# Router logits of a two-stage expert layer with the tokens held in the array, 16 columns streamed for each tile of tokens

## The chip, the core and the metric

The program runs on one core of a Trainium2 chip. The metric is the device time of one execution in microseconds (us). Engines are called as the profile calls them: PE (TensorE matmuls), PEld (its weight loads), DVE (VectorE), ACT (ScalarE), POOL (GpSimd) and SP (the engine that issues most DMAs).

## The reference

The tokens are 2 x 512 rows of 256 numbers, in float32. Three layers follow one another, each on a layernorm of its input and each added to it: an expert layer (half weight), a retention layer with an MLP, and the same expert layer again with the same weights. What the change touches is the router of the expert layer, cut here to its core:

```python
h = hidden_states.reshape(-1, 256)                      # 256 features of each token
shared = silu(h @ sWg) * (h @ sWu) @ sWd
router_logits = h @ gate_w.T                            # gate_w is 16 x 256
routing_weights = sigmoid(router_logits)
topk_w, topk_idx = top_k(routing_weights, 8)
topk_w = topk_w / (sum(topk_w, axis=-1) + 1e-06) * 2.5
comb = zeros((T, 16)).at[arange(T)[:, None], topk_idx].add(topk_w)
eo = einsum('eti,eih->eth', silu(g) * u, Wd)            # g, u: all 16 experts on all tokens
routed = einsum('eth,te->th', eo, comb)
return shared + routed
```

## The kernel before

**Tiles and precision.** The 1024 tokens are 8 tiles of 128 (T), in two halves of 4 (TH); a half is 512 columns. Every product of large matrices is made of three matmuls of float32r operands: each operand is split into a rounded head (`_hi`, made by ACT) and a rest (`_lo`, made by DVE or POOL), and `three` (L449) issues head by head, rest by head and head by rest. The 256 features are two chunks (k) of 128 partitions. The transposed tokens stand in `yT_hi` and `yT_lo`.

**Parts.** PE runs the first expert layer ("moe0"), the retention, the MLP (16 units `up(u)`/`down_again(u)`, L655 to L687) and the second expert layer ("moe1"). An expert layer is 18 slabs (2 shared, 16 routed), each for two halves h: `gate_up` (12 matmuls of 512 columns) and `down` (12 matmuls of 256 columns). `slabs` (L251) walks them in pairs j = 0, 1, and calls `between(1)` to `between(4)` between the first four (slab, half) steps; what an engine does there is written out by hand for each engine, in `between` for moe0 and `between_later` for moe1.

**The router.** For each half, `logits` (L565) holds the 16 gate columns of a chunk in the array and streams the half's 512 tokens: 6 matmuls, with the logits 16 partitions high and 512 wide in a bank of `ps`. ACT takes the sigmoid (`probabilities`, L915, into `probT`), PE transposes `probT` back tile by tile (`probabilities_transposed`, L577, 4 transposes of 16 columns), ACT copies the result (`keep_probabilities`, L922, into `prob`), and DVE's `combination` (L1131) picks the eight largest and writes `comb`. PE transposes `comb` (`weights_transposed`, L585), ACT copies that to `combT` and sends it to memory, from where SP loads one expert's row, broadcast over the partitions, for each slab and half.

**Where these steps stand.** There are four: (moe0, half 0) ahead of the first slab; (moe0, half 1) in `between(2)`; (moe1, half 0) inside the MLP, with the logits after `up(13)`, the transposes after `up(14)`, and ACT's two operations after unit 13's `head_down`; (moe1, half 1) in `between_later(3)` and `(4)`. Each sigmoid needs another table in ACT than Silu, Copy and Gelu around it, so a table load stands ahead of it and one behind it.

**Semaphores.** An engine works its list in order. PE waits for `probT_done` before the transposes of the probabilities, for `comb_done` before those of the weights, and for `hlo_done` and `dlo_done` (the rests of the hidden values, from DVE, and of the down weights, from POOL) before a `down`.

Of the kernel before, what the change touches and what calls it, by code (L numbers as in the profile page):

```python
# [46 lines left out]
E = 16  # L47
# [10 lines left out]
def build(nc, a):  # L58
    ctx = ExitStack()
    with ctx:  # L60
# [33 lines left out]
        gate = sb("gate", [E, D])  # L94
        gT_hi = sb("gT_hi", [P, KD, E], F32R)
        gT_lo = sb("gT_lo", [P, KD, E], F32R)
        probT = sb("probT", [E, T * P])
        prob = sb("prob", [P, T, E])
        top8 = sb("top8", [P, T, TOPK])
        rest = sb("rest", [P, T, E])  # L100
# [77 lines left out]
        yT_done, yhi_done, ylo_done = sem("yT_done"), sem("yhi_done"), sem("ylo_done")  # L178
        gT_done, ghi_done, glo_done = sem("gT_done"), sem("ghi_done"), sem("glo_done")

        logits_done, probT_done, probtr_done, prob_done = sem("logits_done"), sem("probT_done"), sem("probtr_done"), sem("prob_done")
        route, comb_done = sem("route"), sem("comb_done")
        combT_done, combT_kept = sem("combT_done"), sem("combT_kept")

# [263 lines left out]
        def _(pe):  # L448
# [116 lines left out]
            def logits(m, h):  # L565

                if (m, h) == (0, 0):
                    pe.wait_ge(glo_done, 1)
                cols = slice(h * HALF, (h + 1) * HALF)
                for k in range(KD):  # L570

                    pe.wait_ge(ylo_done, 12 * m + KD * h + k + 1)
                    last = three(ps[0:E, ACC + KD * h, :], gT_hi[:, k, :], gT_lo[:, k, :], yT_hi[:, k, cols], yT_lo[:, k, cols],
                                 k == 0, k == KD - 1)
                last.then_inc(logits_done, 1)

            def probabilities_transposed(m, h):  # L577

                pe.wait_ge(probT_done, 2 * m + h + 1)
                for t in range(TH):  # L580
                    done = nc.tensor.transpose(ps[:, ACC + KD * h + 1, t * E:(t + 1) * E],
                                               probT[:, (TH * h + t) * P:(TH * h + t + 1) * P], ident[0:E, 0:E])
                done.then_inc(probtr_done, 1)

            def weights_transposed(m, h):  # L585

# [5 lines left out]
            def moe(part):  # L592

                n0, count, m = PART[part]
                stage = 3 * m
                if m == 0:
                    transpose_first_tokens()
                    logits(m, 0)

                def between(i):  # L600
                    if i == 1:
                        probabilities_transposed(m, 0)
                        transpose_tokens(stage, 1)
                    elif i == 2:
                        logits(m, 1)
                    elif i == 3:
                        weights_transposed(m, 0)
                        probabilities_transposed(m, 1)
                    else:
                        down(n0, 0, 0, part)  # L610
                        down(n0 + 1, 1, 0, part)

                def between_later(i):

                    if i == 1:
                        weights_transposed(m, 0)
                    elif i == 2:
                        down(n0, 0, 0, part)
                        transpose_tokens(stage, 1)
                        down(n0 + 1, 1, 0, part)  # L620
                    elif i == 3:
                        logits(m, 1)
                    else:
                        probabilities_transposed(m, 1)

                slab_part(part, between if m == 0 else between_later)

# [27 lines left out]
            def mlp():  # L655


                up(0)
                out_project(T - 3)
                up(1)  # L660
                numerators(T - 1)
                out_transposed(T - 2)
                up(2)
                down_again(0)
                out_project(T - 2)
                up(3)
                down_again(1)
                out_transposed(T - 1)
                up(4)
                down_again(2)  # L670
                out_project(T - 1)
                up(5)
                down_again(3)
                up(6)
                down_again(4)
                transpose_tokens(2, 1)
                for u in range(FC - 1, MLP):
                    up(u)
                    if u == FC + 4:
                        transpose_tokens(3, 0)  # L680
                    elif u == FC + 5:
                        logits(1, 0)
                    elif u == FC + 6:
                        probabilities_transposed(1, 0)
                    down_again(u - 2)
                down_again(MLP - 2)
                down_again(MLP - 1)  # L687
# [162 lines left out]
        def _(act):  # L850
# [64 lines left out]
            def probabilities(m, h):  # L915
                act.wait_ge(logits_done, 2 * m + h + 1)
                if m > 0:
                    act.wait_ge(probtr_done, h + 1)
                nc.scalar.activation(probT[:, h * HALF:(h + 1) * HALF], ps[0:E, ACC + KD * h, :],  # L919
                                     ACT.Sigmoid).then_inc(probT_done, 1)  # L920

            def keep_probabilities(m, h):  # L922
                act.wait_ge(probtr_done, 2 * m + h + 1)
                if m > 0:
                    act.wait_ge(comb_done, h + 1)
                nc.scalar.activation(prob[:, TH * h:TH * (h + 1), :],
                                     ps[:, ACC + KD * h + 1, 0:TH * E].rearrange("p (t e) -> p t e", e=E),
                                     ACT.Copy).then_inc(prob_done, 1)

            def keep_weights(m, h):  # L930

# [8 lines left out]
            def moe(part):  # L940
                m = PART[part][2]
                if m == 0:
                    head_of_tokens(3 * m, 0)
                    probabilities(m, 0)

                def between(i):
                    if i == 1:
                        keep_probabilities(m, 0)
                        head_of_tokens(3 * m, 1)
                    elif i == 2:  # L950
                        probabilities(m, 1)
                    elif i == 3:
                        keep_weights(m, 0)
                        keep_probabilities(m, 1)
                    else:
                        attention_weights()
                        keep_weights(m, 1)

                def between_later(i):
                    if i == 1:  # L960
                        keep_weights(m, 0)
                    elif i == 2:
                        head_of_tokens(3 * m, 1)
                    elif i == 3:
                        probabilities(m, 1)
                    else:
                        keep_probabilities(m, 1)
                        keep_weights(m, 1)

                slab_part(part, between if m == 0 else between_later)  # L970
# [7 lines left out]
            def mlp_unit(u):  # L978
                n, j, q = MOE + u, u % 2, 2 * MOE + u

                def hidden_head():
                    act.wait_ge(act_done, q + 1)
                    act.wait_ge(down_done, q - 3)
                    nc.scalar.activation(hT_hi[:, j, u // 2 % 2], hid[:, j], ACT.Copy).then_inc(hhi_done, 1)

                act.wait_ge(gu_done, q + 1)
                act.wait_ge(hlo_done, q - 1)
                nc.scalar.activation(hid[:, j], ps[:, 2 * j, :], ACT.Gelu_apprx_tanh,
                                     bias=fc1_b[:, u % FC:u % FC + 1]).then_inc(act_done, 1)
                if u < MLP - 2:  # L990
                    head_gate_up(n + 2, j, "fc")
                    hidden_head()
                else:
                    hidden_head()
                    head_gate_up(n + 2, j, "moe1")
                if u == FC + 4:
                    head_of_tokens(3, 0)
                if u >= 2:
                    head_down(n, j, "fc")

            def mlp():
# [9 lines left out]
                for u in range(4, MLP):  # L1011
                    mlp_unit(u)
                    if u == FC - 2:
                        head_of_tokens(2, 1, final_w)
                    elif u == FC + 5:
                        probabilities(1, 0)
                        keep_probabilities(1, 0)

            def keep_v(t):
                act.wait_ge(vg_done, t + 1)  # L1020
# [77 lines left out]
        def _(dve):  # L1098
# [124 lines left out]
            def moe(part, ready, first_half):  # L1223
# [9 lines left out]
                def between(i):  # L1233
                    if i == 1:
                        rest_of_tokens(3 * m, 1)
                    elif i == 2:
                        combination(m, 0)
                    elif i == 4:
                        combination(m, 1)

                def between_later(i):
                    if i == 1:
                        normalise(3 * m, of_half(1), x, rstd, True)
                    elif i == 2:
                        rest_of_tokens(3 * m, 1)
                    elif i == 4:
# [399 lines left out]
```

## Time and profile before

| what | value |
|---|---|
| median of 3 runs | 466.71 us (465.95 to 466.81) |
| the profiled execution | 466.67 us |
| its span, first to last instruction | 464.9 us, granted clock 0.993 |
| PE busy | 441.9 us (95%) |
| DVE, ACT, POOL busy | 283.5, 209.6, 177.8 us |
| PE's share of the chain that ended last | 82% |

Times of rows are microseconds from the start of the span; 1.8 us of the execution lie outside it. A group of matmuls is read by the starts of its first matmul and of the next group's first: the ends are modelled and overlap.

### The profile page before, as it was taken

How to read it: one execution, taken by the hardware profiler on the slowest of the kernel's cores; microseconds unless marked ns; L12 is line 12 of the kernel's file. 1: busy time of each engine (PE TensorE's matmuls, PEld its weight loads, DVE VectorE, ACT ScalarE, POOL GpSimd, SP SyncE). 2: the span in 40 equal slices, each digit the busy share in tenths (PEclk: the TensorE clock that was granted, in tenths of full speed). 3: DMA queues.
4: the chain of work that ended last, by engine and by line, in shares of the span. 5: the costliest groups of instructions: out<-in, count | busy, mean ns of one | idle time of the engine just before them, and what ended most of it. 6: DMA issues, size and time to landing. Idle time of an engine off the chain costs nothing.

```text
span 464.9 us, 8557 instructions
## 1 busy us (share of the span) xinstructions
PE 441.9 (95%) x2800; PEld 371.6 (80%) x2800; DVE 283.5 (61%) x531; ACT 209.6 (45%) x387; POOL 177.8 (38%) x173
## 2 busy tenths in 40 slices
PE   6999999999999999999889998797999999999995
PEld 2688888888888896677678886675888888888885
DVE  5664855555565588867876775654655555555544
ACT  3684343344344323453366666535433434433421
POOL 5224622122233125678688684422222212212210
PEclk8899999999999999999999999999999999999999
DMA  8305433345643210000003232230525234234302
GB/s 249 108 28 163 118 125 109 99 133 155 209 143 95 47 45 3 1 1 2 1 1 88 73 91 72 71 90 0 177 87 147 90 90 135 91 100 133 100 7 90
DMA packets 46666, 41.47 MB, mean 89 GB/s; under 512 B 4320, under 2 KB 37360, under 8 KB 46640
## 3 DMA queue, kind: packets, MB, share of 16 engines
q1 hardware_dynamic: 46336, 40.92, 29.2%
q8 instruction: 15, 0.25, 0.2%
q10 hardware_dynamic: 304, 0.21, 0.2%
q14 instruction: 11, 0.09, 0.1%
HBM read 39.94 MB, written 1.18 MB: 88 GB/s over the span
## 4 chain that ended last, share of the span: by engine, by line
PE 82%; DVE 8%; POOL 4%; ACT 3%; issue 2%; DMA 1%; DVEq 0%; ACTq 0%; POOLq 0%
PE ps L451 26%; PE ps L453 25%; PE ps L455 25%; DVE y L1113 1%; POOL f L1547 1%; PE ps L733 1%; PE ps L476 1%; DVE stats L1103 1%; DVE hid L1175 1%; PE ps L764 1%; DVE hT_lo L1184 1%; ACT hT_hi L911 1%; DMA x<-in_x 1%; DVE yT_lo L1128 1%; ACT L919 1%
## 5 line engine op out<-in xcount | busy, mean ns | idle before, releaser
L451 PE MATMUL ps<-yT_hi,gu_hi 128*128 128x512 f32 x304 | 121.8, 401 | 0.0
L453 PE MATMUL ps<-yT_hi,gu_lo 128*128 128x512 f32 x304 | 120.7, 397 | 0.0
L455 PE MATMUL ps<-yT_lo,gu_hi 128*128 128x512 f32 x304 | 120.5, 396 | 0.0
L1184 DVE TENSOR_TENSOR hT_lo<-hid,hT_hi 128x512 fp32r<-128x512 f32 x72 | 65.7, 912 | 72.0 <-ACT hT_hi L911 72.0
L451 PE MATMUL ps<-d_hi,hT_hi 128*128 128x256 f32 x336 | 95.7, 285 | 4.5 <-POOL d_lo L1482 2.7
L453 PE MATMUL ps<-d_hi,hT_lo 128*128 128x256 f32 x336 | 95.0, 283 | 0.0
L455 PE MATMUL ps<-d_lo,hT_hi 128*128 128x256 f32 x336 | 94.9, 283 | 0.0
L1482 POOL TENSOR_TENSOR d_lo<-raw_d,d_hi 128x256 fp32r<-128x256 f32 x50 | 42.3, 847 | 118.9 <-ACT d_hi L880 118.9
L1474 POOL TENSOR_TENSOR gu_lo<-raw_gu,gu_hi 128x512 fp32r<-128x512 f32 x34 | 45.1, 1327 | 86.8 <-ACT gu_hi L874 86.6
L1172 DVE TENSOR_TENSOR sw<-sg,bc 128x512 f32<-128x512 f32 x64 | 46.4, 725 | 43.5 <-ACT sg L890 43.4
L890 ACT ACTIVATE sg<-ps 128x512 f32<-128x512 f32 x72 | 43.0, 597 | 63.3 <-PE ps L455 61.4
L451 PEld LDWEIGHTS ps<-d_hi,hT_hi 128*128 128x128 f32 x336 | 63.8, 190 | 8.7 <-POOL d_lo L1482 3.2
L455 PEld LDWEIGHTS ps<-yT_lo,gu_hi 128*128 128x128 f32 x304 | 57.5, 189 | 13.3
L453 PEld LDWEIGHTS ps<-d_hi,hT_lo 128*128 128x128 f32 x336 | 64.1, 191 | 3.2
L451 PEld LDWEIGHTS ps<-yT_hi,gu_hi 128*128 128x128 f32 x304 | 57.8, 190 | 10.6 <-issue 0.5
L453 PEld LDWEIGHTS ps<-yT_hi,gu_lo 128*128 128x128 f32 x304 | 57.8, 190 | 9.9
L455 PEld LDWEIGHTS ps<-d_lo,hT_hi 128*128 128x128 f32 x336 | 64.1, 191 | 0.0
L911 ACT ACTIVATE hT_hi<-hid 128x512 fp32r<-128x512 f32 x72 | 45.1, 627 | 30.7 <-DVE hid L1175 29.7
L880 ACT ACTIVATE d_hi<-raw_d 128x256 fp32r<-128x256 f32 x50 | 20.9, 418 | 60.4 <-PE ps L455 59.8
L1175 DVE TENSOR_TENSOR hid<-sw,ps 128x512 f32<-128x512 f32 x64 | 44.0, 688 | 5.8
L874 ACT ACTIVATE gu_hi<-raw_gu 128x512 fp32r<-128x512 f32 x34 | 21.3, 629 | 20.2 <-PE ps L455 20.1
L1547 POOL TENSOR_TENSOR f<-f_in,nhalf 128x16 f32<-128x16 f32 x8 | 23.3, 2917 | 11.1 <-DVE f_in L1371 11.1
(152 smaller groups left out, 538.3 us busy)
## 6 DMA issues: line engine op xcount, KB each, us to landing
bc<-comb_T SPq DMA_DIRECT2D x64, 256.0 KB, 3.5
raw_gu<-in_Wg SPq DMA_DIRECT2D x32, 128.0 KB, 2.8
raw_gu<-in_Wu SPq DMA_DIRECT2D x32, 128.0 KB, 2.7
raw_d<-in_Wd SPq DMA_DIRECT2D x32, 128.0 KB, 2.0
raw_gu<-in_fc_w SPq DMA_DIRECT2D x16, 128.0 KB, 2.1
raw_d<-in_fc_w SPq DMA_DIRECT2D x16, 128.0 KB, 2.2
x<-in_x SPq DMA_DIRECT2D x4, 256.0 KB, 3.6
cos_t<-in_cos_t SPq DMA_DIRECT2D x4, 256.0 KB, 3.9
```

The lines of the kernel that those rows point to most:

```text
L451: nc.tensor.matmul(dst, w_hi, m_hi, start=start, stop=False, skip_group_check=True)
L453: nc.tensor.matmul(dst, w_lo, m_hi, start=False, stop=False, skip_group_check=True)
L455: last = nc.tensor.matmul(dst, w_hi, m_lo, start=False, stop=stop, skip_group_check=True)
L874: nc.scalar.activation(gate_up_of(n, j)[0], raw_gu[:, j], ACT.Copy).then_inc(guhi_done, 1)
L890: nc.scalar.activation(sg[:, j], ps[:, j, :], ACT.Silu).then_inc(act_done, 1)
L911: nc.scalar.activation(hT_hi[:, j, hidden_slot(n, j, h, part)], hid[:, j], ACT.Copy).then_inc(hhi_done, 1)
L1172: nc.vector.tensor_tensor(sw[:, j], sg[:, j], bc[:, j, h, :], ALU.mult).then_inc(sw_done, 1)
L1175: nc.vector.tensor_tensor(hid[:, j], weighted[:, j], ps[:, 2 + j, :], ALU.mult).then_inc(hid_done, 1)
L1184: nc.vector.tensor_tensor(hT_lo[:, j, slot], hid[:, j], hT_hi[:, j, slot].bitcast(F32), ALU.subtract).then_inc(hlo_done, 1)
L1474: nc.gpsimd.tensor_tensor(lo.rearrange("p m c i -> p (m c i)"), raw_gu[:, j].rearrange("p m c i -> p (m c i)"), hi.rearrange("p m c i -> p ...
L1482: nc.gpsimd.tensor_tensor(lo, raw_d[:, j], hi.bitcast(F32), ALU.subtract).then_inc(dlo_done, 1)
L1547: nc.gpsimd.tensor_tensor(f[:], f_in[:], nhalf[:], ALU.pow).then_inc(f_done, 1)
```

## The change

`logits` now holds a tile's 128 tokens of a chunk in the array and streams the 16 gate columns: the operands of `three` change sides, and there are 4 tiles x 2 chunks x 3 = 24 matmuls of 16 columns where 6 of 512 were. The logits come out with the tokens on the partitions, so that one activation of ACT, 128 partitions by 64, takes the sigmoid and writes `prob`. `probT`, its four groups of transposes on PE and the four copies on ACT go. DVE's `combination` moves one place forward at three of its four places: from `between(2)` to `between(1)`, and twice from `between(4)` to `between(3)`. In the MLP the sigmoid stands ahead of unit 13's `head_down` on ACT, no longer behind it.

```diff
             def logits(m, h):
                 if (m, h) == (0, 0):
                     pe.wait_ge(glo_done, 1)
-                cols = slice(h * HALF, (h + 1) * HALF)
                 for k in range(KD):
                     pe.wait_ge(ylo_done, 12 * m + KD * h + k + 1)
-                    last = three(ps[0:E, ACC + KD * h, :], gT_hi[:, k, :], gT_lo[:, k, :], yT_hi[:, k, cols], yT_lo[:, k, cols],
-                                 k == 0, k == KD - 1)
+                    for t in range(TH):
+                        cols = slice((TH * h + t) * P, (TH * h + t + 1) * P)
+                        last = three(ps[:, ACC + KD * h, t * E:(t + 1) * E], yT_hi[:, k, cols], yT_lo[:, k, cols],
+                                     gT_hi[:, k, :], gT_lo[:, k, :], k == 0 and t == 0, k == KD - 1)
                 last.then_inc(logits_done, 1)
-            def probabilities_transposed(m, h):
-                pe.wait_ge(probT_done, 2 * m + h + 1)
-                for t in range(TH):
-                    done = nc.tensor.transpose(ps[:, ACC + KD * h + 1, t * E:(t + 1) * E],
-                                               probT[:, (TH * h + t) * P:(TH * h + t + 1) * P], ident[0:E, 0:E])
-                done.then_inc(probtr_done, 1)
...
             def probabilities(m, h):
                 act.wait_ge(logits_done, 2 * m + h + 1)
                 if m > 0:
-                    act.wait_ge(probtr_done, h + 1)
-                nc.scalar.activation(probT[:, h * HALF:(h + 1) * HALF], ps[0:E, ACC + KD * h, :],
-                                     ACT.Sigmoid).then_inc(probT_done, 1)
-
-            def keep_probabilities(m, h):
-                act.wait_ge(probtr_done, 2 * m + h + 1)
-                if m > 0:
                     act.wait_ge(comb_done, h + 1)
                 nc.scalar.activation(prob[:, TH * h:TH * (h + 1), :],
-                                     ps[:, ACC + KD * h + 1, 0:TH * E].rearrange("p (t e) -> p t e", e=E),
-                                     ACT.Copy).then_inc(prob_done, 1)
+                                     ps[:, ACC + KD * h, 0:TH * E].rearrange("p (t e) -> p t e", e=E),
+                                     ACT.Sigmoid).then_inc(prob_done, 1)
...
                 def between(i):
                     if i == 1:
                         rest_of_tokens(3 * m, 1)
-                    elif i == 2:
                         combination(m, 0)
-                    elif i == 4:
+                    elif i == 3:
                         combination(m, 1)
```

PE, the start of moe0, before: the six matmuls of the first logits behind the transposes of the tokens (`y`), and the first of `gate_up`.

```order
L464 MATMUL ps<-ident,y 128x128 x8
L451 MATMUL ps<-yT_hi,gT_hi 16x512
L453 MATMUL ps<-yT_hi,gT_lo 16x512
L455 MATMUL ps<-yT_lo,gT_hi 16x512
...
L451 MATMUL ps<-yT_hi,gu_hi 128x512
```

The same place on PE now; the three matmuls stand eight times ahead of `gate_up`.

```order
L463 MATMUL ps<-ident,y 128x128 x8
L450 MATMUL ps<-gT_hi,yT_hi 128x16
L452 MATMUL ps<-gT_hi,yT_lo 128x16
L454 MATMUL ps<-gT_lo,yT_hi 128x16
...
L450 MATMUL ps<-yT_hi,gu_hi 128x512
```

The name behind the comma is the operand held in the array: it was the gate (16 columns to load), and is now a tile of tokens (128 columns to load). The other three logits change in the same way.

ACT, end of the MLP, before: `hT_hi` and `d_hi` of unit 13, the router's two operations between two table loads, then unit 14.

```order
L984 ACTIVATE hT_hi<-hid 128x512
L880 ACTIVATE d_hi<-raw_d 128x256
L919 ACT_TABLE_LOAD
L919 ACTIVATE probT<-ps 16x512
L926 ACTIVATE prob<-ps 128x64
L988 ACT_TABLE_LOAD
L988 ACTIVATE hid<-ps,fc_b 128x512
```

The same place on ACT now.

```order
L960 ACTIVATE hT_hi<-hid 128x512
L905 ACT_TABLE_LOAD
L905 ACTIVATE prob<-ps 128x64
L866 ACTIVATE d_hi<-raw_d 128x256
L964 ACT_TABLE_LOAD
L964 ACTIVATE hid<-ps,fc_b 128x512
```

The sigmoid passed unit 13's `d_hi`, and one of the two operations is gone.

DVE, moe1, before: the hidden values of (slab 0, half 1) and (slab 1, half 1), then the combination of half 1.

```order
L1126 TENSOR_TENSOR yT_lo<-ps,yT_hi 128x512 x2
L1175 TENSOR_TENSOR hid<-sg,ps 128x512
L1184 TENSOR_TENSOR hT_lo<-hid,hT_hi 128x512
L1175 TENSOR_TENSOR hid<-sg,ps 128x512
L1184 TENSOR_TENSOR hT_lo<-hid,hT_hi 128x512
L1136 MAX top<-prob 128x8 x4
L1140 MATCH_REPLACE rest<-top,prob 128x16 x4
```

The same place on DVE now.

```order
L1101 TENSOR_TENSOR yT_lo<-ps,yT_hi 128x512 x2
L1150 TENSOR_TENSOR hid<-sg,ps 128x512
L1159 TENSOR_TENSOR hT_lo<-hid,hT_hi 128x512
L1111 MAX top<-prob 128x8 x4
L1115 MATCH_REPLACE rest<-top,prob 128x16 x4
L1117 TENSOR_TENSOR sel<-prob,rest 128x64
...
L1150 TENSOR_TENSOR hid<-sg,ps 128x512
```

The combination passed the `hid` and `hT_lo` of (slab 1, half 1); in moe0 it passes one such pair at each of its two places.

## Rows read from the trace of the kernel before

**Rows 1.** The page: busy us of each engine; PE's granted clock in 40 slices.

```profile
PE 441.9 (95%) x2800; PEld 371.6 (80%) x2800; DVE 283.5 (61%) x531; ACT 209.6 (45%) x387; POOL 177.8 (38%) x173
PEclk8899999999999999999999999999999999999999
```

**Rows 2.** The page: the chain that ended last, by engine.

```profile
PE 82%; DVE 8%; POOL 4%; ACT 3%; issue 2%; DMA 1%; DVEq 0%; ACTq 0%; POOLq 0%
```

**Rows 3.** Waits of PE: us in total, times, longest.

```profile
PE ps L451 <- POOL d_lo L1482: 2.7, 2, 1.7
PE ps L589 <- DVE comb L1150: 2.6, 2, 2.4
...
PE ps L581 <- ACT probT L919: 1.1, 1, 1.1
```

**Rows 4.** Stretches: length, then busy PE, PEld, DVE, ACT, POOL, then clock, DMA.

```profile
8.60:11.90 3.30, 1.38 (x4) 0.57 (x4) 2.20 (x5) 1.42 (x3) 1.15 (x1) 0.51 0.99 322
11.90:15.30 3.40, 3.37 (x8) 1.73 (x9) 2.07 (x9) 1.54 (x3) 1.09 (x2) 0.50 0.92 250
15.30:18.70 3.40, 3.40 (x20) 2.67 (x19) 2.07 (x5) 2.19 (x4) 0.91 (x2) 0.97 0.18 49
```

**Rows 5.** Timeline of PE, start of moe0: start, us, instruction.

```profile
11.93 0.59 PE L451 MATMUL ps<-yT_hi,gT_hi 128*16 128x512 f32 x1 [1.29 <-DVE yT_lo L1126]
...
14.45 0.63 PE L451 MATMUL ps<-yT_hi,gu_hi 128*128 128x512 f32 x1
...
17.79 0.42 PE L581 MATMUL ps<-ident,probT 16*128 16x16 f32 x4
18.13 1.09 PE L476 MATMUL ps<-ident,y 128*128 128x128 f32 x8
...
21.82 0.39 PE L451 MATMUL ps<-yT_hi,gT_hi 128*16 128x512 f32 x1
...
27.18 0.50 PE L451 MATMUL ps<-yT_hi,gu_hi 128*128 128x512 f32 x1
```

**Rows 6.** Timeline of weight loads, two loads behind transposes.

```profile
18.95 0.19 PEld L451 LDWEIGHTS ps<-yT_hi,gu_hi 128*128 128x128 f32 x1
19.07 0.19 PEld L453 LDWEIGHTS ps<-yT_hi,gu_lo 128*128 128x128 f32 x1
```

**Rows 7.** Groups of PE by form: records, busy us, mean ns.

```profile
L749 PE MATMUL ps<-v,qkp 128*128 128x136 f32 x24 | 4.1, 292 | 0.1
```

**Rows 8.** Timeline of PE, end of the MLP.

```profile
283.36 0.39 PE L451 MATMUL ps<-yT_hi,gT_hi 128*16 128x512 f32 x1
...
284.74 0.28 PE L451 MATMUL ps<-d_hi,hT_hi 128*128 128x256 f32 x1
...
286.18 0.40 PE L451 MATMUL ps<-yT_hi,gu_hi 128*128 128x512 f32 x1
...
288.81 0.42 PE L581 MATMUL ps<-ident,probT 16*128 16x16 f32 x4 [1.07 <-ACT probT L919]
...
298.14 0.39 PE L451 MATMUL ps<-d_hi,hT_hi 128*128 128x256 f32 x1 [1.66 <-POOL d_lo L1482]
```

**Rows 9.** Timeline of ACT and POOL there.

```profile
289.51 1.28 ACT L988 ACT_TABLE_LOAD   x1
...
292.89 0.67 ACT L988 ACTIVATE hid<-ps,fc_b 128x512 f32<-128x512 f32 x1
...
296.38 1.71 POOL L1482 TENSOR_TENSOR d_lo<-raw_d,d_hi 128x256 fp32r<-128x256 f32 x1
```

**Rows 10.** Timeline of PE and DVE, first slabs of moe1.

```profile
313.45 0.39 PE L451 MATMUL ps<-yT_hi,gT_hi 128*16 128x512 f32 x1
...
323.48 0.60 PE L589 MATMUL ps<-ident,comb 128*16 128x128 f32 x4 [2.43 <-DVE comb L1150]
323.84 0.48 PE L451 MATMUL ps<-yT_hi,gu_hi 128*128 128x512 f32 x1
...
321.27 0.39 DVE L1136 MAX8 top<-prob 128x8 f32<-128x16 f32 x4
```

More of the change, by code:

```diff
@@ L96, in build @@
         gT_lo = sb("gT_lo", [P, KD, E], F32R)
-        probT = sb("probT", [E, T * P])
         prob = sb("prob", [P, T, E])
@@ L179, in build @@
         gT_done, ghi_done, glo_done = sem("gT_done"), sem("ghi_done"), sem("glo_done")
-        logits_done, probT_done, probtr_done, prob_done = sem("logits_done"), sem("probT_done"), sem("probtr_done"), sem("prob_done")
+        logits_done, prob_done = sem("logits_done"), sem("prob_done")
         route, comb_done = sem("route"), sem("comb_done")
@@ L601, in between @@
                     if i == 1:
-                        probabilities_transposed(m, 0)
                         transpose_tokens(stage, 1)
@@ L607, in between @@
                         weights_transposed(m, 0)
-                        probabilities_transposed(m, 1)
                     else:
@@ L622, in between_later @@
                         logits(m, 1)
-                    else:
-                        probabilities_transposed(m, 1)
                 slab_part(part, between if m == 0 else between_later)
@@ L682, in mlp @@
                         logits(1, 0)
-                    elif u == FC + 6:
-                        probabilities_transposed(1, 0)
                     down_again(u - 2)
@@ L947, in between @@
                     if i == 1:
-                        keep_probabilities(m, 0)
                         head_of_tokens(3 * m, 1)
@@ L953, in between @@
                         keep_weights(m, 0)
-                        keep_probabilities(m, 1)
                     else:
@@ L966, in between_later @@
                     else:
-                        keep_probabilities(m, 1)
                         keep_weights(m, 1)
@@ L997, in mlp_unit @@
                     head_of_tokens(3, 0)
+                elif u == FC + 5:
+                    probabilities(1, 0)
                 if u >= 2:
@@ L1014, in mlp @@
                         head_of_tokens(2, 1, final_w)
-                    elif u == FC + 5:
-                        probabilities(1, 0)
-                        keep_probabilities(1, 0)
             def keep_v(t):
@@ L1245, in between_later @@
                         rest_of_tokens(3 * m, 1)
-                    elif i == 4:
+                    elif i == 3:
                         combination(m, 1)
```

## The prediction

> **What bounds the kernel now.** The page comes first: PE is busy 95% of the span and no other engine above 61% [rows 1]. The chain that ended last gives PE 82% [rows 2]. So a matmul added or removed counts in full, and work of another engine counts only where PE waits for it. The waits of PE then say where that is: of those around the router there are 2.6 us for DVE's `comb` (two times, one of them 2.4) and 1.1 us for ACT's `probT` (once); 2.7 us for POOL's `d_lo` stand at the end of the MLP, near one of the logits [rows 3]. Last come the timelines of the four places. At all but the first, PE runs at a granted clock of full speed, 2.4 GHz; the first logits run at half, 1.2 GHz, which lasts to 15.3 us [rows 4].
>
> **The unit prices.** At full clock matmuls of 512 columns start 0.23 us apart: the six logits take 284.74 - 283.36 = 1.38 us, and it made no difference that only 16 columns had to be loaded for them. Twelve matmuls of 256 columns take 286.18 - 284.74 = 1.44, 0.12 each [rows 8]. At half clock the six logits took 14.45 - 11.93 = 2.52 [rows 5], 0.42 to 0.43 each.
>
> No row shows a float32r matmul of 16 columns with 128 columns to load. Its streaming is short, so I take it to cost its load. Two loads of 128 float32r columns that did not wait for a long stream started at 18.95 and 19.07 [rows 6], 0.11 to 0.12 apart. The upper end is the 0.12 of the 256-column matmuls, which load as much. The lower end is 0.085: four transposes of 16 float32 columns with 128 to load take 18.13 - 17.79 = 0.34 [rows 5]. I take 0.11, by the nearest row, and double that, 0.22, at half clock. So 24 matmuls cost 2.64 at full clock, 1.26 more than the six, and 5.28 at half clock.
>
> A rule speaks against the 0.11, from the other side. The Trainium skill (TensorE: Matmul & The Clock Gate, "Weight-path perf modes — Fast Weight Load (FWL) and DoubleRow") says that a full load of 128 columns of a type other than FP32 goes up to four times as fast. By that rule 24 loads would be an estimated 0.7 us and each place some 2 us cheaper than in my sum. The two starts 0.11 apart speak for a load without it; they are of the very type and shape that the change loads.
>
> **The sum, place by place.** It is made against the profiled execution, 466.67 us, which lies 0.04 below the median.
>
> Place 2 (moe0, half 1): from the first logit at 21.82 to the slab at 27.18 it is 5.36 us [rows 5]. In it are the logits, twelve matmuls of 512 columns, the transposes of `comb` with a short wait, and four transposes of `probT`. Now: 2.64 + 12 x 0.23 + 0.36 (the transposes of `comb`, 323.84 - 323.48 [rows 10]) + 0.1 for the changes of form = 5.86, so +0.5. The wait for `comb` goes, since DVE makes it ahead of a pair of hidden values that PE needs only three groups later. That pair comes some 1.3 us later than it did, and with it ACT's `hT_hi`, sigmoid and next Silu; PE needs the bank of that Silu only a slab later and 1.3 is inside that. If it weren't, the price would be what is left of it, below 0.5.
>
> Place 3 (MLP, then moe1's half 0): PE's logits cost 1.26 more, and the stop at 288.81 (1.07 us idle and 0.35 for the transposes) goes [rows 8]. But the end of the MLP is set elsewhere: PE stands until 298.14 for the last `d_lo`, which POOL makes at 296.38 after a queue that starts with ACT's last `hid` at 292.89 [rows 8, 9]. Before, that `hid` was late because the router's operations and two table loads of 1.28 us stood ahead on ACT. Now PE ends the last up step at 283.36 + 2.64 + 1.44 + 1.38 + 1.44 + 1.38 = 291.64, and its result can be read 0.2 later. ACT is free just before: the moved sigmoid waits for the logits until about 286.3, unit 13's `d_hi` for a `down` until 287.6, and table load and unit 14 take it to about 291.6. So `hid` starts at about 291.9, and all that follows comes 1.0 earlier: -1.0.
>
> Place 4 (moe1, half 1): from 313.45 to 323.84 it is 10.39 us, with a wait of 2.43 for `comb` [rows 10]. DVE began that combination at 321.27, behind the hidden values. Now the sigmoid is ready some 0.5 after the logits or after its table load, whichever is later, at about 316.7, and the combination's 2.2 us end at about 319.0, before PE has done its two slabs. 2.64 + 24 x 0.23 + 0.36 + 0.1 = 8.62, so -1.8. What is late next on DVE is the `hid` of slab 1, at about 319.2, where its matmuls end anyway.
>
> Places 2 to 4: -2.3.
>
> Place 1 (moe0, half 0): from 11.93 to the transposes at 18.13 it is 6.20 us [rows 5]: logits at half clock, a slab that began at half clock, four transposes of `probT`. Here the answer hangs on when the clock rises. Before, it rose at 15.3, when six matmuls of 512 columns for the logits and two for the slab had run without a pause from 11.93 [rows 4, 5]. Now the logits last to 17.21 at half clock, and they stream 16 columns at a time. Earliest: it rises at 15.3 as before, the logits end at 16.26, and the place costs +1.0. Latest that I price: it rises after eight matmuls of 512 columns in a row, as before, now at 20.65; then +3.5. I take 18.7, past the middle, since in 8.6 to 11.9, with PE busy for 1.38 of 3.30 us, the clock stayed at half [rows 4]: by then 3.5 matmuls of the slab are done, 8.5 are left at 0.23, and the transposes start at 20.76, +2.6.
>
> Total: -2.3 + 2.6 = +0.3, so **467.0 us**. A difference below 0.2%, 0.93 us, is about what a measurement of this kernel can't tell from none: the forecast is no change. With 0.12 for a matmul it would be 468.0, with 0.085 464.6.
>
> **Rivals.** (a) The clock rises at 15.3 as before: -2.3 + 1.0, **465.4**. For it: PE never pauses from 11.93 on. Against it: it hardly streams. The Trainium skill (TensorE: Matmul & The Clock Gate, "Part 1: The HAM clock gate") has the gate open by how busy PE was; by that rule, with loads counted as busy, this rival is the outcome, and the traces so far show no stretch of loads alone.
>
> (b) The clock stays at half until after eight long matmuls in a row: -2.3 + 3.5, **467.9**, slower than before. Its place is the first slab, and it decides from a rise at about 19.5 us on. The long stretches of half clock in [rows 4] speak for it.
>
> (c) The load is as short as the transposes' 0.085 or shorter: 463.0 with the early rise, 464.6 with the late, taken as **464**. Against it stand the two loads of [rows 6].
>
> (d) Each matmul is run as two, as the float32 ones of L749 are: 6 tiles by 2 groups are 12 instructions of the program, and there are 24 records [rows 7]. At 0.22 each, places 2 to 4 give +3.1, +1.6 and +0.9, place 1 +5.3: **477.6**. Against it: all float32r matmuls in the profile have one record each (L451 and its neighbours have equal counts), though none is below 256 columns.
>
> (e) The clock falls once more in a group of logits at full speed. If it stayed low for the 6.7 us of [rows 4] it would cost half of that, **470.4**. Against it: PE stands for 2.43 us at place 4 now, and the clock shows no dip there [rows 1].
>
> **How the numbers follow.** Forecast 0.40, (a) 0.30, (b) 0.15, (c), (d) and (e) 0.05 each. The place sums carry some 0.7 us of doubt in either direction. Faster by over 0.2% (below 465.7): 0.22 of (a), 0.03 of the forecast and (c), 0.30. Slower (above 467.6): 0.10 of the forecast, 0.10 of (b), (d) and (e), 0.30. Within: 0.40. The forecast's own range, with (a) and (b) left out, is 466.0 to 468.0. The range for 8 in 10 takes in (a) and (b) with that doubt and leaves (d), (e) and most of (c) out: 464.8 to 469.0.
>
> **What would show it.** Starts of the 16-column matmuls 0.11 apart, one record each; about 2.64 us from the first matmul of each of the later three groups of logits to what follows it; no wait of PE for `comb` in moe1; the last `d_lo` about 1.0 earlier, counted from the third logits; the granted clock back at full at about 18.7. The forecast is wrong if that rise comes at 15.3 or beyond 20, if the starts lie nearer 0.06 or 0.22, or if PE waits at a new place, `hid` of slab 1 above all.

## The result and the profile after

The changed kernel takes 469.97 us (median of 19 runs, 466.96 to 472.71); the kernel before, run beside it, takes 465.21 (19 runs, 464.35 to 467.8). The ratio is 1.0094, 95% interval 1.0072 to 1.0117: it is slower by 0.9%, where no change was forecast and 469.0 was the top of the range. The profiled execution took 469.84 us, its span is 468.0 and its mean granted clock 0.984, against 466.67, 464.9 and 0.993 before: +3.2 us. Of two of the kernels below some executions were disturbed (2 of 12 of the interleaved one, 5 of 12 of the last one, with the one profile of each among them), and their times and ratios leave these out.

The medians lie 4.76 us apart, the two profiled executions 3.2: the profile of before, on which the forecast was built, lies 1.46 above the median of its 19 runs. What follows accounts for the 3.2; where the other 1.5 arises was not looked at.

Two lines of the page of after answer to [rows 1]: busy us of the engines, and PE's granted clock in 40 slices.

```profile
PE 448.5 (96%) x2856; PEld 383.3 (82%) x2856; DVE 283.7 (61%) x531; ACT 207.4 (44%) x383; POOL 176.3 (38%) x173
PEclk9689999999999999999999999999999999999999
```

PE has 56 records more, as 4 x (24 - 6) logits less 16 transposes make it, and is busy 6.6 us longer. The clock line shows the first difference: the second and third slice (11.7 us each) stand at 6 and 8, where before the first two stood at 8.

Waits of PE after (us in total, times, longest), to be read against [rows 3]; the second fence is the one wait of ACT that is new.

```profile
PE ps L450 <- POOL d_lo L1456: 3.8, 2, 2.1
PE ps L450 <- DVE hT_lo L1159: 1.8, 2, 1.0
```

```profile
ACT gu_hi L860 <- DMA raw_gu<-in_sWu: 1.9, 1, 1.9
```

The waits for `comb` and `probT` are gone, as forecast. The wait for `d_lo` at the end of the MLP grew from 2.7 to 3.8, where it was to shrink.

By the four places of the prediction, each from the first logit to the row named there:

| place | before | after | measured | forecast |
|---|---|---|---|---|
| 1, moe0 half 0, to the transposes of `y` | 6.20 | 20.52 - 10.89 = 9.63 | +3.4 | +2.6 |
| 2, moe0 half 1, to the slab behind the transposes of `comb` | 5.36 | 31.55 - 24.14 = 7.41 | +2.05 | +0.5 |
| 3, end of the MLP, to the last `down` | 14.78 | 303.18 - 287.73 = 15.45 | +0.7 | -1.0 |
| 4, moe1 half 1, to the slab behind `comb` | 10.39 | 327.01 - 318.48 = 8.53 | -1.9 | -1.8 |

They add to +4.3. The first logit of this profile starts 1.04 earlier than before (10.89 against 11.93), which leaves 3.25 of the 3.2 measured, so nothing outside the four places has to be looked for in these two executions.

**Places 1 and 2: the clock.** Stretches of after, with the columns of [rows 4]: length, then busy PE, PEld, DVE, ACT, POOL, then clock, DMA share and GB/s.

```profile
9.40:16.00 6.60, 5.21 (x25) 5.14 (x25) 4.26 (x14) 2.37 (x3) 2.00 (x3) 0.50 0.90 264
16.00:19.60 3.60, 3.60 (x10) 2.83 (x11) 0.00 (x0) 2.16 (x4) 0.00 (x0) 0.50 0.00 0
19.60:26.40 6.80, 6.80 (x46) 6.09 (x45) 4.74 (x22) 2.64 (x6) 1.47 (x2) 1.00 0.13 38
26.40:29.80 3.40, 3.40 (x12) 2.82 (x12) 1.02 (x2) 2.98 (x4) 0.00 (x0) 0.51 0.03 6
29.80:33.00 3.20, 3.20 (x17) 2.53 (x16) 0.81 (x2) 2.45 (x5) 0.81 (x1) 0.99 0.01 3
```

The clock is the third column from the end. It stays at half, 1.2 GHz, all through the first logits (10.89 to 16.00) and 3.6 us of long matmuls behind them; it is full, 2.4 GHz, from 19.6; and it falls again at 26.4 to 29.8, with PE busy for all of the 6.80 us ahead of the fall and all of the 3.40 in it. No wait stands near. The timeline of PE shows what was running (start, us, instruction).

```profile
24.28 0.26 PE L454 MATMUL ps<-gT_lo,yT_hi 128*128 128x16 f32 x1
24.39 0.26 PE L450 MATMUL ps<-gT_hi,yT_hi 128*128 128x16 f32 x1
...
26.57 0.36 PE L452 MATMUL ps<-gT_hi,yT_lo 128*128 128x16 f32 x1
26.78 0.36 PE L454 MATMUL ps<-gT_lo,yT_hi 128*128 128x16 f32 x1
26.99 0.77 PE L450 MATMUL ps<-yT_hi,gu_hi 128*128 128x512 f32 x1
27.57 0.63 PE L452 MATMUL ps<-yT_hi,gu_lo 128*128 128x512 f32 x1
27.99 0.63 PE L454 MATMUL ps<-yT_lo,gu_hi 128*128 128x512 f32 x1
```

The 16-column matmuls start 0.11 apart at full clock and 0.21 at half, as priced. The clock falls with the last three of the 24 (26.40 is the start of the first of them), and the long matmuls of the slab then start 0.43 apart instead of 0.23.

**Place 3: a load that came late.** ACT there, after (start, us, instruction, what it waited for).

```profile
290.75 0.22 ACT L905 ACTIVATE prob<-ps 128x64 f32<-128x64 f32 x1
292.11 0.42 ACT L866 ACTIVATE d_hi<-raw_d 128x256 fp32r<-128x256 f32 x1 [1.13 <-PE ps L454]
...
297.11 0.63 ACT L860 ACTIVATE gu_hi<-raw_gu 128x512 fp32r<-128x512 f32 x1 [1.92 <-DMA raw_gu<-in_sWu]
297.64 0.40 ACT L866 ACTIVATE d_hi<-raw_d 128x256 fp32r<-128x256 f32 x1
297.95 0.67 ACT L964 ACTIVATE hid<-ps,fc_b 128x512 f32<-128x512 f32 x1
```

POOL and SP's queue beside it, after.

```profile
292.60 0.73 POOL L1456 TENSOR_TENSOR d_lo<-raw_d,d_hi 128x256 fp32r<-128x256 f32 x1 [2.88 <-ACT d_hi L866]
```

```profile
293.82 0.39 SPq L318 DMA_DIRECT2D raw_gu<-in_sWg  x1
294.26 0.46 SPq L320 DMA_DIRECT2D raw_gu<-in_sWu  x1
```

And the same loads before.

```profile
288.16 0.39 SPq L319 DMA_DIRECT2D raw_gu<-in_sWg  x1
288.59 0.46 SPq L321 DMA_DIRECT2D raw_gu<-in_sWu  x1
```

Counted from the first logit, `in_sWu` is issued at +5.23 before (288.59 - 283.36) and at +6.53 after (294.26 - 287.73). SP issues it behind a load of `down` weights that waits for POOL's `d_lo` of unit 13 (292.60); that waits for ACT's `d_hi` (292.11); and `d_hi` for `down(11)` on PE, ahead of which the logits stand, now 1.2 us longer. The load lands a median of 2.6 us after issue, at about 296.9. Before it took 2.4 and landed at about 291.0, some 1 us ahead of its use. On ACT's list these weights (`gu_hi`, moe1's first) stand ahead of unit 15's `hid`. So `hid` starts 10.22 after the first logit (297.95 - 287.73), not 9.53 as before [rows 9] and not 8.5 as forecast. Without the 1.92 of waiting it would have been 8.30 (an estimate from these rows). The same wait stands in the profile of each of the seven kernels below that keep the changed form of the third logits ahead of `down(11)`: 1.1 to 2.0 us at the longest.

**Place 4** goes as forecast. DVE, after, with the row of before in [rows 10].

```profile
321.70 0.41 DVE L1111 MAX8 top<-prob 128x8 f32<-128x16 f32 x4 [0.42 <-ACT prob L905]
...
323.64 0.23 DVE L1125 SCALAR_TENSOR_TENSOR comb<-sel,rsum 128x64 f32<-128x64 f32 x1
324.21 0.69 DVE L1150 TENSOR_TENSOR hid<-sg,ps 128x512 f32<-128x512 f32 x1 [0.34 <-PE ps L454]
```

`comb` is done at 323.87, and PE takes it at 326.65 without a wait. The `hid` behind it waits for its matmuls, not for DVE.

### The profile page after: what moved, and what is told of

Read it like the earlier page. It is cut to its first block, busy times and chain, and to the rows that moved or that the text cites. A ratio compares the mean times of both kernels' runs of the same rounds, so it can differ in the third digit from the quotient of the medians.

```text
span 468.0 us, 8663 instructions
## 1 busy us (share of the span) xinstructions
PE 448.5 (96%) x2856; PEld 383.3 (82%) x2856; DVE 283.7 (61%) x531; ACT 207.4 (44%) x383; POOL 176.3 (38%) x173
## 4 chain that ended last, share of the span: by engine, by line
PE 84%; DVE 6%; POOL 4%; issue 2%; ACT 2%; DMA 1%; SPq 0%; DVEq 0%; ACTq 0%; POOLq 0%
PE ps L450 27%; PE ps L452 26%; PE ps L454 26%; POOL f L1521 1%; PE ps L719 1%; DVE y L1088 1%; PE ps L475 1%; DVE stats L1078 1%; PE ps L750 1%; POOL d_lo L1456 1%; DMA x<-in_x 1%; DVE yT_lo L1103 1%; DMA raw_gu<-in_sWu 1%; POOL rstd L1434 1%; PE ps L760 1%
## 5 line engine op out<-in xcount | busy, mean ns | idle before, releaser
L450 PE MATMUL ps<-yT_hi,gu_hi 128*128 128x512 f32 x304 | 123.1, 405 | 0.0
L1456 POOL TENSOR_TENSOR d_lo<-raw_d,d_hi 128x256 fp32r<-128x256 f32 x50 | 41.3, 825 | 121.3 <-ACT d_hi L866 121.3
L860 ACT ACTIVATE gu_hi<-raw_gu 128x512 fp32r<-128x512 f32 x34 | 21.3, 630 | 23.6 <-PE ps L454 21.7
L1521 POOL TENSOR_TENSOR f<-f_in,nhalf 128x16 f32<-128x16 f32 x8 | 23.3, 2916 | 11.1 <-DVE f_in L1345 11.1
```

Source lines behind the costliest of these rows:

```text
L450: nc.tensor.matmul(dst, w_hi, m_hi, start=start, stop=False, skip_group_check=True)
L860: nc.scalar.activation(gate_up_of(n, j)[0], raw_gu[:, j], ACT.Copy).then_inc(guhi_done, 1)
L1456: nc.gpsimd.tensor_tensor(lo, raw_d[:, j], hi.bitcast(F32), ALU.subtract).then_inc(dlo_done, 1)
L1521: nc.gpsimd.tensor_tensor(f[:], f_in[:], nhalf[:], ALU.pow).then_inc(f_done, 1)
```

## The experiments

The theory that went in (C): 16 columns streamed for each load keep the granted clock down or let it fall, though PE never pauses, and the rest of the loss is the late load at place 3. The rival (R): the matmuls simply cost more, by their number and their loads, and the clock is incidental. All kernels ran in five rounds beside the kernel before; ratios are to it, with 95% intervals.

### moe0 undone

The router of moe0 back in its old form and at its old places; moe1 as changed.

```diff
+        OLD = [(0, 0), (0, 1)]
...
+                    if (m, h) in OLD:
+                        cols = slice(h * HALF, (h + 1) * HALF)
+                        last = three(ps[0:E, ACC + KD * h, :], gT_hi[:, k, :], gT_lo[:, k, :], yT_hi[:, k, cols], yT_lo[:, k, cols],
+                                     k == 0, k == KD - 1)
+                        continue
```

> The router of moe0 stands here in the old form and at its old places; moe1 keeps the change. Theory C (the clock): the loss of the changed kernel lies in the granted clock of the first 30 us, where streams of 16 columns let it rise late and fall again; then this run has the clock of the kernel before (rise at about 15 us, no second fall) and gains what moe1 showed, +0.7 at the end of the MLP and -1.9 at the first slabs: 464.0 us, ratio 0.997. Rival R (the matmuls): each of the four groups of logits costs its own extra time and the chain behind it, about 1.1 us each, and the clock is chance: half of the loss stays, 467.4 us, ratio 1.005.

Measured: 464.16 us, ratio 0.9962 (0.9941 to 0.9984), where theory C had 464.0. So moe0's part of the change costs 5.8 us against the changed kernel's median, more than the whole loss, and moe1's part alone is a gain of 0.4%. In its profile the clock rises at 15.5 as before, no fall follows in moe0, and one stands at the fourth logits (315.9).

### Each half of moe0 undone

The same edit of PE and ACT for half 0 only (place 1), then for half 1 only (place 2). DVE's combination stays at the changed places in both.

```diff
-        OLD = [(0, 0), (0, 1)]
+        OLD = [(0, 0)]
```

The second kernel has `[(0, 1)]` there.

> Only the first logits (moe0, half 0) stand in the old form; the second, third and fourth are as changed. Theory C: the clock rises at about 15 us as before; whether the second logits let it fall again is the question: 464.7 us without that fall, 466.7 with it in every run, between them if it falls in some. Rival R: a quarter of the loss goes, 468.5 us.

> Only the second logits (moe0, half 1) stand in the old form; the first are as changed. Theory C: the late rise stays (granted clock at half to 18.5 to 22 us, 2.6 to 3.4 us dearer than before) and nothing falls later: 467 to 468 us. Rival R: a quarter of the loss goes, 468.5 us, and the clock's rise differs from run to run as in the kernel before.

Measured: half 0 undone 466.69, ratio 1.0014 (0.9981 to 1.0046); half 1 undone 469.99, ratio 1.0093 (1.0062 to 1.0124). The first is what C had with a fall at the second logits in every run, but its runs spread from 463.26 to 469.9. The second is a miss: it was to bring 2 to 3 us and brought nothing. Its profile says why. Stretches, columns as above.

```profile
11.10:21.30 10.20, 9.49 (x34) 8.59 (x35) 4.13 (x14) 4.02 (x6) 1.72 (x3) 0.50 0.42 115
291.00:294.40 3.40, 3.40 (x15) 3.01 (x14) 1.99 (x17) 1.49 (x3) 0.73 (x1) 0.50 0.00 0
321.70:325.10 3.40, 3.40 (x9) 2.62 (x9) 2.02 (x18) 2.28 (x4) 0.00 (x0) 0.50 0.00 0
```

The late rise of place 1 stayed (its logits are 11.81 to 16.71), and the clock fell at the third logits (287.83 to 290.31) and the fourth (318.92 to 321.40) too, where it had not in the profile of the changed kernel. With half 0 undone the clock rises at 15.6, as before the change, and falls in or behind the second, third and fourth logits (25.9, 288.7 and 319.4). So a fall is not tied to place 2: it can come at each group, and the places don't add.

### Wider streams with the same loads

Is it the loads, the number of matmuls, or what is streamed? The same 24 matmuls with the same 128-column loads at the same places, but each streams 256 columns (the 16 gate columns read 16 times over), then 128. The extra columns are computed and not used. The 256-column kernel differs in one thing more: it waits for the rests of both chunks ahead of its first logit (PE stands 2.02 us there, 1.40 in the changed kernel).

```diff
-                        last = three(ps[:, ACC + KD * h, t * E:(t + 1) * E], yT_hi[:, k, cols], yT_lo[:, k, cols],
-                                     gT_hi[:, k, :], gT_lo[:, k, :], k == 0 and t == 0, k == KD - 1)
+                        wide = lambda g: g[:, k, :].unsqueeze(1).to_broadcast([P, 256 // E, E])
+                        dst = ps[:, ACC + KD * h + t // 2, t % 2 * 256:(t % 2 + 1) * 256]
+                        last = three(dst.rearrange("p (r e) -> p r e", e=E), yT_hi[:, k, cols], yT_lo[:, k, cols],
+                                     wide(gT_hi), wide(gT_lo), k == 0 and t % 2 == 0, k == KD - 1)
```

> The changed kernel with the same number of matmuls, the same weight loads and the same places, but each of the 96 matmuls of the logits streams 256 columns (the 16 gate columns sixteen times over) and only 16 of them are read. Theory C (thin streams let the clock stay low or fall): the 256 columns hide under the load, 0.12 us a matmul, and the clock rises at about 15 us and falls in no group of logits; 466.0 to 466.8 us, ratio 1.003, and a narrower spread of runs than the changed kernel's. Rival R2 (the clock answers to something else of the change, the weight loads or the missing transposes): the clock does what it does in the changed kernel, and with 0.01 us more for each matmul the time is 470 to 471 us, ratio 1.011.

> The changed kernel with 128 columns streamed by each of the 24 matmuls, the 16 gate columns repeated eight times; loads, count of matmuls and places are those of the changed kernel, and one of 128 columns costs the same 0.11 us. Theory C (the granted clock answers to how many columns are streamed): between the variant of 256 columns (ratio 1.003) and the changed kernel (1.009), at about 1.005, and the first logits end nearer to the rise of the clock than with 16. Rival S (anything long enough counts alike): as with 256 columns, 1.002 or below, since it also costs less time than they do. Rival N (only matmuls longer than their load count): as with 16 columns, 1.009.

Measured: 256 columns 467.35 us, ratio 1.0033 (1.0008 to 1.0058); 128 columns 469.36, ratio 1.0067 (1.0041 to 1.0094). With 256 the logits stream sixteen times as much and the kernel is faster than the changed one: the ratio is the one that C had, the time 0.55 above its range, and the rival's 470 to 471 (R2) is excluded. That excludes R too: loads, count and order are equal. Stretches of the 256-column kernel: the second, third and fourth logits (starting 21.36, 283.68 and 315.73), and the one long fall it has.

```profile
21.30:24.30 3.00, 3.00 (x25) 2.97 (x25) 2.48 (x18) 0.31 (x1) 0.63 (x1) 1.00 0.16 46
283.60:286.60 3.00, 3.00 (x26) 2.96 (x25) 2.06 (x2) 2.71 (x4) 0.91 (x2) 1.00 0.18 44
...
297.20:304.00 6.80, 5.23 (x21) 4.44 (x20) 3.13 (x5) 0.15 (x1) 1.87 (x2) 0.50 0.36 103
315.70:318.60 2.90, 2.90 (x25) 2.87 (x24) 1.83 (x2) 2.46 (x3) 1.29 (x1) 1.00 0.00 0
```

The clock is 1.00 in all three, and it rises at 13.9, inside the first logits, which end at 14.9. The fall at 297.2 lies where PE waits 1.89 and 1.57 us for `d_lo`. The 128-column kernel shows the same in its profile (no fall in the later three groups, one of 6.8 us at the end of the MLP), but its rise comes at 17.1 and its ratio's interval holds C's 1.005 and reaches the rival N's 1.009: the time doesn't settle how much of the cure 128 columns are. It also gives the price of place 2 without a fall: 27.99 - 22.20 = 5.79 us, +0.43 over before; the forecast was +0.5. So the fall alone made the other 1.6 of place 2's +2.05.

Over the profiles, without the interleaved and the last kernel's, 11 of the 16 second to fourth groups that stream 16 columns had a fall in them or up to 1.4 us behind them; none of 6 groups of 128 or 256 columns had, and none of 11 groups of 512 columns in the old form. All 33 began at full clock. The first groups, which stand behind a wait of PE and mostly at half clock, show it in the rise: it came 3.1 to 3.6 us after the first logit with 512 columns (four profiles; in a fifth the clock was full ahead of it), 3.5 after it with 256, 7.3 with 128 and 7.8 to 10.1 with 16 (four profiles).

### Short matmuls between long ones

moe0's 16-column matmuls two by two between the 512-column matmuls of the slabs, instead of 24 in a row.

```diff
-                    logits(m, 0)
...
+                    gate_up(n, j, h, part, place, pieces(h) if place == "first" and j == 0 and part == "moe0" else ())
```

> The matmuls of 16 columns of moe0 are all there, but stand two by two between the twelve 512-column matmuls of the slab that followed them; ACT takes each sigmoid after that slab. PE does the same work and the same weight loads. Theory C: with long matmuls between, the clock rises about as before and doesn't fall again: the two groups cost their 24 x 0.11 us each and no more, about 465.5 us, ratio 1.001. Rival R: as the changed kernel, 469.6 us, ratio 1.009.

Measured: 469.74 us (465.14 to 472.09), ratio 1.0072 (1.0043 to 1.0101). A miss: spreading them was to give 465.5, and the median is where R had it. Two stretches of its one profile: the first mixed slab (13.15 to 22.81) with the transposes and long matmuls behind it, and the second (28.37 to 33.49).

```profile
16.00:26.00 10.00, 10.00 (x37) 8.93 (x38) 3.83 (x8) 3.18 (x6) 0.86 (x2) 0.50 0.05 13
28.30:33.50 5.20, 5.20 (x37) 4.69 (x37) 2.04 (x6) 2.10 (x4) 0.73 (x1) 1.00 0.11 28
```

In the first, PE is busy for 10.00 of 10.00 us, to 22.8 with two short matmuls behind each long one, and the clock stays at half all the time. In the second, with the same mixture, it stays full. So long matmuls among the short ones did not bring the rise sooner in this execution, and the clock did not fall in the mixed group that began at full. The ten executions stand at a mean clock of 0.979 to 0.990, six of them at 0.981 or below, where the changed kernel's stand at 0.977 to 0.988; two came to 465.14 and 466.87. Whether mixing by itself delays the rise is not shown beyond the one profile.

### The late load

The third logits behind `down(11)` instead of ahead of it, and their sigmoid behind unit 13's `head_down`, so that the chain to SP is not held back.

```diff
-                    elif u == FC + 5:
-                        logits(1, 0)
...
+                    if u == FC + 5:
+                        logits(1, 0)
```

> The changed kernel with the third logits one group later on PE, behind the down step of unit 11, and the sigmoid behind unit 13's d_hi on ACT as before the change. Theory Q (the queue): in the changed kernel the logits held back that down step, d_hi and d_lo of unit 13, so SP's load of the last down weights and the loads of moe1's first weights queued behind it, and ACT waited 1.9 us for them. Then ACT's wait for the sWu load goes here, and from the start of up(13) to the last down step it is 15.1 us at full clock (16.85 in the changed kernel, 16.2 before): 468.2 us in the median, ratio 1.006. Rival: the end of the MLP is set by ACT's own list with its two table loads; then that stretch stays at 16.5 to 17 us and the time at 469.6.

Measured: 467.19 us, ratio 1.0013 (0.9984 to 1.0043), 2.8 us below the changed kernel; expected were 468.2. SP and ACT there.

```profile
289.37 0.39 SPq L318 DMA_DIRECT2D raw_gu<-in_sWg  x1
289.81 0.46 SPq L320 DMA_DIRECT2D raw_gu<-in_sWu  x1
```

```profile
293.11 0.61 ACT L860 ACTIVATE gu_hi<-raw_gu 128x512 fp32r<-128x512 f32 x1
```

`in_sWu` is issued 2.63 after the first logit and ACT's wait for it is gone; PE waits once for `d_lo`, not twice. From the start of `up(13)` to the last `down` it is 300.72 - 284.34 = 16.38 us, against 303.18 - 286.33 = 16.85 with the late load, though 3.4 us of it ran at half clock (290.8 to 294.2); 15.1 was expected at full clock. The chain is shown: with the logits moved, the load is early and the wait is gone. How much of the 2.8 is the load and how much other falls of the clock is not.

### The combination

DVE's combination alone, both ways: the changed kernel with the combination back at its old places, and the kernel before with only moe1's half 1 combined one place sooner (and `keep_probabilities` moved on ACT to make that possible), all logits in the old form.

```diff
-                    elif i == 3:
+                    elif i == 4:
                         combination(m, 1)
```

> The changed kernel with DVE's combination back at the three places it had before. Theory C (the early combination is what shortens moe1's half 1): PE waits for comb again in moe1, by 2 to 2.5 us, and the time is 472.2 us, ratio to before 1.014 (1.011 to 1.017). Rival P (the transposes and copies that left are the gain, and the combination's place is worth little): the wait stays below 0.6 us and the ratio is 1.010.

> The kernel before with one edit: in moe1 the copy of the probabilities of half 1 stands ahead of slab 1's hT_hi on ACT and the combination one place sooner on DVE; all logits in the old form. Theory C with the sum of the prediction: the 2.4 us wait of PE for comb goes, nothing is added to PE, and the clock is that of the kernel before: 462.8 us, ratio 0.995. Rival: the wait moves to the hidden values that the combination now precedes, and the gain is below 1 us, ratio 0.998 or more.

Measured: combination back, 474.19 us, ratio 1.0184 (1.0147 to 1.022); old form with the sooner combination, 463.34, ratio 0.9953 (0.9927 to 0.9978), as expected. Undone, the wait of PE is back.

```profile
329.42 0.60 PE L581 MATMUL ps<-ident,comb 128*16 128x128 f32 x4 [2.05 <-DVE comb L1125]
```

Place 4 is 329.77 - 319.02 = 10.75 there, 2.2 more than after. The other 2 us of the run's time were not expected; its profile has three falls of the clock, one of them right behind this wait (330.5 to 333.9). The earlier combination is the gain of the change, and it needs no new form of the logits.

### A version that beats both, and one that was to

The old form with the sooner combination, and at the end of the MLP the transposes of the probabilities behind `down(12)`, their copy behind unit 15 on ACT, and half 0's combination behind `hidden_rest(15)` on DVE.

```diff
-                    elif u == FC + 6:
-                        probabilities_transposed(1, 0)
+                    if u == FC + 6:
+                        probabilities_transposed(1, 0)
```

> e8 with a second edit at the end of the MLP: the transposes of the third probabilities stand behind down step 12 on PE, the copy of the probabilities behind unit 15 on ACT, and the combination behind the last hidden rest on DVE. If the end of the MLP is set by ACT's list, it gains up to 0.7 us over e8 (462.1 us, ratio 0.9935), held there by the load of sWu, which lands just ahead of its use; if the loads set it already, 0 to 0.2 us over e8.

Measured: 461.46 us, ratio 0.9902 (0.9868 to 0.9936), better than the expected 0.9935. From the third logits to the last `down` it is 293.40 - 280.36 = 13.04 us, 1.74 less than before, where up to 0.7 was expected. The last `d_lo` takes 0.72 us where before took 1.71 [rows 9], and its page shows a clock line of nines; why that `d_lo` is shorter was not tested.

```profile
292.63 0.72 POOL L1483 TENSOR_TENSOR d_lo<-raw_d,d_hi 128x256 fp32r<-128x256 f32 x1
```

The other kernel keeps the changed form in moe1 only, with the third logits behind `down(11)`. It differs from its expectation in one thing: DVE's combination in moe0 stands at the changed places, not the old.

> moe0's router in its old form and at its old places, moe1's as changed, with the third logits behind down(11) and their sigmoid behind unit 13's head_down. Theory A (the costs found so far add up): 464.4 of the variant with the old moe0 alone, less the 2.8 that the move behind down(11) gave: 461.6 us, ratio 0.991 (0.987 to 0.994), and ACT does not wait for the weights of the second expert layer. Rival (the move gave mostly other falls of the clock, not time on the chain): 463.5 to 464.4, ratio 0.995 to 0.997.

Measured: 465.08 us (461.17 to 466.71), ratio 0.9977 (0.9944 to 1.001). The median is a miss for theory A and lies 0.7 above the rival's times, whose ratio the interval holds. The fastest run, at a mean clock of 0.998, is what adding up gave (461.6); the other six ran at 0.984 to 0.991. That fits savings given back to the clock at the short logits that are left, as the rival had it, but this was not separated.

## Why the prediction was wrong

**Right.** The price of a matmul: 0.11 at full clock and 0.21 to 0.22 at half, one record each, so (c) and (d) are out; the third and fourth logits took 2.60 and 2.59, against 2.64. The fast load of the Trainium skill (TensorE: Matmul & The Clock Gate, "Weight-path perf modes — Fast Weight Load (FWL) and DoubleRow") is not seen on these float32r loads: 0.11 apart, not a quarter of it. Place 4, -1.9 against -1.8, with the wait for `comb` gone and no new wait at the `hid` of slab 1. Place 2 as far as its work goes (+0.43 against +0.5, by the 128-column kernel).

**Wrong, place 2: the clock (+1.6).** Rival (e) happened, with a chance of 0.05. The step that failed is the reason against it: "PE stands for 2.43 us at place 4 now, and the clock shows no dip there" was taken to show that what is milder than a wait is safe. A group of 16-column matmuls is not milder: PE never pauses in it, and yet the clock fell in or behind 11 of 16. And one profile without a dip at a wait shows little: with the combination put back, the clock did fall right behind such a wait of 2.05 us. Its price was put too high, 3.4 for a fall of 6.7 us; the fall at place 2 lasted 3.4 us and cost 1.6.

**Wrong in size, place 1 (+0.8).** The direction and mechanism held: the clock stays down through the short logits and rises 3.6 us into the slab. The term that was mis-sized is the time of the rise, 18.7: that is 6.8 after the first logit, and it came 8.7 after it (19.6 - 10.89), behind eight long matmuls at half clock, which is what rival (b) had with a chance of 0.15. Counted from the first logit of before it is 20.7, beyond the 20 that was named as a sign of being wrong. In three variants with the same first logits it came 7.8 to 10.1 after the first of them, so no single figure would have done. Rival (a) leaned on the rule that the clock opens by how busy PE is (TensorE: Matmul & The Clock Gate in the Trainium skill, "Part 1: The HAM clock gate"). With loads counted as busy it does not hold here: the clock stayed at half through the 24 matmuls of the first logits and fell in the second with PE busy 6.80 of the 6.80 us before; the measurement decides.

**Wrong, place 3 (+1.7): a queue that was not followed.** The step that failed is the path to unit 15's `hid`: the forecast followed PE and ACT, found ACT free 1 us sooner, and put the loads on the way at no wait without a reason. ACT's own work came out as forecast (8.30 without the wait, against 8.5). But ahead of that `hid` stands `gu_hi` of moe1's first weights, whose load SP issues behind a chain PE `down(11)`, ACT `d_hi`, POOL `d_lo`, SP. Before, the load landed some 1 us ahead of its use, which no wait shows. The logits, 1.2 longer and ahead of that `down`, moved the whole chain by 1.3, while ACT came to use it earlier.

Together: 1.6 + 0.8 + 1.7 = 4.1, less 0.1 by which place 4 and the work of place 2 came out cheaper: that is the 4.0 between the places' +4.3 and the forecast's +0.3. By luck the profile shows only 2.8 of it (469.84 against 467.0), since its first logit starts 1.04 earlier for reasons that the forecast did not treat.

## What to carry to other kernels

A matmul group that is priced by its starts must also be priced by what it does to the clock of the work around it: at place 2 the short streams, each with a full load, cost some 1.2 us more in themselves and 1.6 more by the fall in and behind them, and with PE at 100% only the clock column showed it. When work is put ahead of an instruction on the critical engine, follow what that instruction releases through every queue, the DMA queue last, and look for loads that land just in time: they show no wait before and a new one after. A change made of two parts should be run as two: the gain here was the earlier combination, and the old form with that alone beats both kernels.

## What the runs showed of the hardware that was not expected

- The granted clock falls from 2.4 to 1.2 GHz while PE is 100% busy: 6.80 of 6.80 us ahead of the fall at 26.4 were busy, the last 2.3 of them with 16-column matmuls. With 256 columns and the same loads it is 1.00 in all three later groups.
- At half clock it can stay there under nearly full work: 9.49 of 10.20 us busy at 0.50 (half 1 undone, 11.1 to 21.3), with short logits and then long matmuls.
- Whether a given group is followed by a fall differs between executions. The changed kernel's 19 runs stand in three groups: five of 466.96 to 468.38 at a mean clock of 0.987 to 0.988, nine of 469.56 to 470.4 at 0.980 to 0.984, five of 472.09 to 472.71 at 0.977 to 0.981. So one profile cannot tell where a kernel of this kind loses its clock. It is not settled what decides it in a given execution.
